# First-layer score columns of a graph-attention block: VectorE reductions against spread attention vectors instead of turned head weights

## What was changed

The attention vectors are loaded right after the adjacency. TensorE spreads them: `spread_a(h)` transposes each 128-element part, read as a 128 x 128 tile with a stride of zero, so that every partition of a PSUM bank holds a[h, :O] and a[h, O:] as rows (16 transposes in all). VectorE then multiplies the head's weights as they lie by these rows and sums along the free axis: `head_columns(h)` is four multiply-and-reduce operations of 128 x 256, which give the four columns (two halves of f, two of s) of one head; `wv_columns` keeps them. `turn_w`, `keep_wt`, `head_rows`, `keep_head_rows`, `turn_columns` and `place_a` are gone. The orders of all four engines, the waits inside TensorE's list, the order of the heads and the bank tables are new as well; some operations move to another engine: the low parts of the head weights (`wv_low`) from VectorE to GpSimd, `own_scaled` of batches 0 and 1 from VectorE to ScalarE, `x_plus_bias(1)` from VectorE to GpSimd. TensorE's list gains two groups of `warm_up(2, ...)`, products of zeros. The core of the diff, with the first parts of the orders:

```diff
-        a_z = sb("a_z", [P, H, DT, NF])
+        wv_columns = sb("wv_columns", [P, DT, NF])
         wo_columns = sb("wo_columns", [P, KT, 2])
-        head_rows_kept = sb("head_rows_kept", [NF, D])
...
+        BANK_BIAS = 0
+        BANK_SPREAD = [1, 4, 0, 1]
+        BANK_H1T = [3, 6, 4, 2]
...
             load_first()
             load_adjacency()
+            load_a_heads()
             load_wij(0)
             load_wij(1)
             load_first_bias()
             load(1)
             load(2)
             load(3)
-            load_a_heads()
             load_head(0)
...
-            def place_a(h):
-
-                pool.wait_ge(a_heads_in, 16)
-                pool.wait_ge(constants, CONST_IDENT)
-                nc.gpsimd.tensor_copy(a_z[:, h, :, :].rearrange("p f (s g) -> p f s g", g=H)[:, :, :, h], a_h[:, h, :, :]).then_inc(constants, 1)
...
             wij_low(0)
+            wij_low(1)
             rstd_1(1)
-            wij_low(1)
             x_plus_bias(0)
             rstd_1(2)
-            place_a(0)
             h1_low(1)
-            place_a(1)
-            place_a(2)
-            place_a(3)
+            x_plus_bias(1)
+            wv_low(0)
             rstd_2(0)
+            h1_low(2)
+            wv_low(1)
             rstd_1(3)
-            h1_low(2)
             rstd_2(1)
             h1_low(3)
...
-            def turn_w(h):
+            def spread_a(h):
 
                 pe.wait_ge(constants, CONST_IDENT)
-                pe.wait_ge(*head_landed(h))
-                for f in range(DT):
+                pe.wait_ge(a_heads_in, 16)
+                for s in range(2):
                     for o in range(DT):
-                        c = NF + h * D + o * P
-                        last = nc.tensor.transpose(tiles(BANK_WT[h])[:, o, f * P:(f + 1) * P], wv[:, f, c:c + P], ident[:, :])
-                last.then_inc(wt_psum, 1)
-
-            def head_rows(h):
-
-                pe.wait_ge(constants, CONST_A)
-                pe.wait_ge(wt_and_rows_kept, h + 1)
-                for o in range(DT):
-                    last = nc.tensor.matmul(head_row, a_z[:, h, o, :], wv_t[:, h * DT + o, :],
-                                            start=(h == 0 and o == 0), stop=(h == H - 1 and o == DT - 1))
-                last.then_inc(columns_psum, 1)
-
-            def turn_columns():
-
-                pe.wait_ge(wt_and_rows_kept, H + 1)
-                for f in range(DT):
-                    last = nc.tensor.transpose(head_column[:, f, :], head_rows_kept[:, f * P:(f + 1) * P], ident[0:NF, 0:NF])
-                last.then_inc(columns_psum, 1)
+                        last = nc.tensor.transpose(tiles(BANK_SPREAD[h])[:, s, o * P:(o + 1) * P],
+                                                   a_h[:, h, o, s:s + 1].to_broadcast([P, P]), ident[:, :])
+                last.then_inc(spread_psum, 1)
 
...
             warm_up(18, 0)
             turn_adjacency()
+            spread_a(0)
             gathered(0)
+            turn_h1(0)
             pe.wait_ge(degrees, 2)
-            turn_h1(0)
             spread_bias()
+            spread_a(1)
             own_products(0)
             neighbour_products(0)
             pe.wait_ge(deg_b_ready, 2)
-            turn_w(0)
-            turn_w(1)
+            spread_a(2)
             turn_h1(1)
             gathered(1)
-            turn_w(2)
-            turn_w(3)
+            pe.wait_ge(columns1_ready, 1)
+            spread_a(3)
+            pe.wait_ge(x1_ready, 1)
+            warm_up(2, 5)
             own_products(1)
-            pe.wait_ge(wt_and_rows_kept, 3)
-            head_rows(0)
-            head_rows(1)
-            head_rows(2)
-            head_rows(3)
+            neighbour_products(1)
+            pe.wait_ge(columns1_ready, 2)
+            warm_up(2, 4)
             turn_h1(2)
-            neighbour_products(1)
-            pe.wait_ge(x1_ready, 1)
+            pe.wait_ge(columns1_ready, 3)
             turn_h2(0)
-            turn_columns()
+            pe.wait_ge(x1_ready, 2)
             gathered(2)
+            features(1, 0)
             features(0, 0)
-            features(1, 0)
-            pe.wait_ge(x1_ready, 2)
+            features(2, 0)
+            pe.wait_ge(aht_lo, 3)
+            own_products(2)
...
-            def keep_wt(h):
-                act.wait_ge(wt_psum, h + 1)
-                nc.scalar.activation(wv_t[:, h * DT:(h + 1) * DT, :], tiles(BANK_WT[h]), ACT.Copy).then_inc(wt_and_rows_kept, 1)
-
-            def keep_head_rows():
-                act.wait_ge(columns_psum, H)
-                nc.scalar.activation(head_rows_kept[:, :], head_row, ACT.Copy).then_inc(wt_and_rows_kept, 1)
 
...
+            affine_1(0, 1)
             affine_1(0, 0)
-            affine_1(0, 1)
+            wij_high(0)
             h1_high(0)
             setup_degrees()
-            wij_high(0)
             wij_high(1)
+            own_scaled(0)
             aht_high(0)
             h1t_high(0)
             setup_bias()
             affine_1(1, 0)
             affine_1(1, 1)
...
+            def head_columns(h):
+
+                dve.wait_ge(spread_psum, h + 1)
+                dve.wait_ge(*head_landed(h))
+                dve.wait_ge(columns1_ready, h - 1 if h > 1 else 0)
+                for n, (f, s) in enumerate((f, s) for f in range(DT) for s in range(2)):
+                    last = nc.vector.tensor_tensor_reduce(junk[:, 4 * (h % 2) + n, :], wv[:, f, NF + h * D:NF + (h + 1) * D],
+                                                          tiles(BANK_SPREAD[h])[:, s, :], 1.0, 0.0, ALU.mult, ALU.add,
+                                                          wv_columns[:, f, s * H + h:s * H + h + 1])
+                last.then_inc(columns1_ready, 1)
+
             def head_columns_high():
-                dve.wait_ge(columns_psum, H + 1)
-                nc.vector.tensor_copy(wv_s[0][:, :, 0:NF], head_column).then_inc(columns1_ready, 1)
+                dve.wait_ge(columns1_ready, COLUMNS1)
+                nc.vector.tensor_copy(wv_s[0][:, :, 0:NF], wv_columns[:, :, :]).then_inc(columns1_ready, 1)
 
             def head_columns_low():
-                keep_low(wv_s[1][:, :, 0:NF], head_column, wv_s[0][:, :, 0:NF], columns1_ready, COLUMNS1_HI, columns1_ready)
+                keep_low(wv_s[1][:, :, 0:NF], wv_columns[:, :, :], wv_s[0][:, :, 0:NF], columns1_ready, COLUMNS1_HI, columns1_ready)
...
             adjacency_high()
             adjacency_low()
             h1_low(0)
-            own_scaled(0)
+            setup_mask()
             statistics_1(1)
+            aht_low(0)
             h1t_low(0)
-            aht_low(0)
             shift_1(1)
             statistics_1(2)
-            own_scaled(1)
-            setup_mask()
+            head_columns(0)
             first_residual(0)
+            shift_1(2)
             statistics_2(0)
-            shift_1(2)
+            head_columns(1)
+            aht_low(1)
             h1t_low(1)
-            x_plus_bias(1)
-            wv_low(0)
             statistics_1(3)
             shift_2(0)
-            wv_low(1)
-            aht_low(1)
-            layer2_columns(0)
-            layer2_columns(1)
+            head_columns(2)
+            first_residual(1)
+            head_columns(3)
+            statistics_2(1)
             head_columns_high()
+            h2t_low(0)
             shift_1(3)
             head_columns_low()
-            first_residual(1)
-            h2t_low(0)
-            statistics_2(1)
+            layer2_columns(0)
+            shift_2(1)
+            layer2_columns(1)
+            keep_f12(0)
```

More of the change, by code:

```diff
@@ L793, in _ @@
-            pe.wait_ge(hh_ready[0], 4)
+            turn_p(3, 3)
+            turn_p(1, 3)
+            pe.wait_ge(pt_lo[0], 4)
+            turn_p(2, 3)
+            pe.wait_ge(wh_lo[2], 4)
+            rows_of(2, 2)
+            head_out(0, 3)
+            pe.wait_ge(z_ready[2], 3)
             ffn_hidden(1)
             head_out(2, 3)
-            pe.wait_ge(z_ready[2], 3)
+            turn_p(4, 2)
+            pe.wait_ge(pt_lo[3], 4)
+            head_out(1, 3)
             head_out(3, 3)
-            turn_p(4, 2)
+            pe.wait_ge(hh_ready[0], 4)
@@ L1150, in _ @@
             elu_exp(4, 0)
-            elu_exp(0, 2)
             leaky(0, 3)
+            leaky(3, 3)
             features_high(0, 3)
+            normalise(3, 2)
+            pt_high(2, 2)
             leaky(1, 3)
+            out_high(0)
             elu_exp(1, 2)
-            pt_high(2, 2)
+            elu_exp(2, 2)
+            leaky(2, 3)
             probs(0, 3)
             pt_high(3, 2)
-            out_high(0)
+            leaky(4, 1)
+            probs(4, 1)
+            probs(2, 3)
@@ L1593, in _ @@
             layer2_columns_high()
             inverse(1, 0)
+            keep_f12(1)
             first_residual(2)
-            h1t_low(3)
-            keep_f12(1)
             inverse(2, 0)
-            features_low(1, 0)
             aht_low(3)
-            pt_low(1, 0)
```

(100 more changed lines are left out.)

442 lines of the change are left out of this document (195 added, 247 removed).

## The computation

```
Wh   = einsum('bnf,hfo->bhno', x, W)            # x: h after norm and ReLU; W: 4 heads, 256 x 256 each
f1   = einsum('bhno,ho->bhn', Wh, a[:, :O])     # = x @ (W[h] @ a[h, :O])
f2   = einsum('bhno,ho->bhn', Wh, a[:, O:])     # = x @ (W[h] @ a[h, O:])
e    = leaky(f1[:, :, :, None] + f2[:, :, None, :], 0.01);  e = where(adj > 0, e, -1e9)
attn = softmax(e);   h = elu(attn @ Wh)         # four heads side by side, 1024 features
# then a second layer of the same form with one head, elu, a feed-forward part, layer norm, residual
```

## The kernel as it stood

| | before |
|---|---|
| device time, median of 3 runs | 151.16 us (149.79 to 151.38) |
| time of the profiled execution | 150.69 us |
| span of the profiled execution, 8 cores | 147.2 to 147.9 us |
| TensorE (PE) busy | 138.5 us (94%), 1054 matmuls |
| VectorE (DVE) busy | 126.9 us (86%) |
| ScalarE (ACT) busy | 114.6 us (78%) |
| GpSimd (POOL) busy | 54.0 us (37%) |
| share of PE in the chain that ended last | 85% |
| mean granted clock of the 8 cores | 0.986 to 0.996 |

### One profiled run, no edit

One profiled execution on the slowest core, in us unless ns is written; L12 is line 12 of the kernel. 1 busy time (PEld: TensorE's weight loads), 2 busy tenths in 40 slices (PEclk: granted clock), 3 DMA queues, 4 the chain that ended last, 5 costly groups with the idle time before them and its releaser, 6 DMA issues.

```text
span 147.4 us, 3396 instructions; the slowest of 8 cores (147.2 to 147.9 us)
## 1 busy us (share of the span) xinstructions
PE 138.5 (94%) x1054; PEld 129.1 (88%) x1054; DVE 126.9 (86%) x394; ACT 114.6 (78%) x273; POOL 54.0 (37%) x60
## 2 busy tenths in 40 slices
PE   6989999999999999999999999999999999979950
PEld 2378967999999999999999999999999999958830
DVE  1488997999879999979999889779985999898993
ACT  4296997698999998978998989899965995175520
POOL 2139834076195200462000760229319030500532
PEclk9999999999999999999999999999999999999998
DMA  4899992000000000000000000000020000020022
GB/s 95 221 313 281 232 193 62 2 0 4 0 0 0 7 0 0 2 7 0 0 0 2 4 0 0 4 2 0 0 71 7 0 0 4 0 71 0 0 73 73
DMA packets 6708, 6.39 MB, mean 43 GB/s; under 512 B 801, under 2 KB 6562, under 8 KB 6690
## 3 DMA queue, kind: packets, MB, share of 16 engines
q1 hardware_dynamic: 6690, 6.17, 15.7%
HBM read 5.12 MB, written 1.05 MB: 42 GB/s over the span
## 4 chain that ended last, share of the span: by engine, by line
PE 85%; DVE 4%; issue 3%; ACT 3%; DMA 2%; POOL 1%; POOLq 1%; SPq 0%; ACTq 0%; DVEq 0%
PE bank L464 53%; PE bank L612 16%; PE bank L474 9%; PE bank L574 3%; PE bank L508 2%; DMA x_all<-in_x_dram 2%; PE bank L500 1%; DVE x_all L1544 1%; DVE st L1285 1%; POOLq L34 1%; POOL rs L295 1%; POOL rs L342 0%; ACT h_f L893 0%; ACT h_hi L907 0%; DVE ot_lo L1246 0%
## 5 line engine op out<-in xcount | busy, mean ns | idle before, releaser
L961 ACT ACTIVATE p_all<-z_all,negm 128x256 f32<-128x256 f32 x40 | 19.9, 503 | 1.2 <-DVE negm L1403 1.2
L950 ACT ACTIVATE z_all<-z_all,f 128x256 f32<-128x256 f32 x40 | 17.9, 502 | 1.8 <-DVE m L1393 1.8
L384 POOL TENSOR_TENSOR p_all<-p_all,rinv 128x512 f32<-128x512 f32 x7 | 8.0, 1146 | 28.2 <-DVE rinv L1419 28.2
L1393 DVE CUSTOM_DVE_ANT_0 z_all<-bank,mask 128x256 f32<-128x256 f32 x40 | 14.6, 420 | 1.7 <-issue 0.8
L1246 DVE TENSOR_TENSOR pt_lo<-bank,pt_hi 128x512 fp32r<-128x512 f32 (+1 forms) x19 | 12.3, 659 | 1.9 <-ACT pt_hi L975 1.8
L391 POOL TENSOR_TENSOR ob<-hh_all,b_r 128x512 f32<-128x512 f32 (+1 forms) x5 | 5.3, 1065 | 23.4 <-DVE hh_all L1456 14.3
L342 POOL TENSOR_TENSOR rs<-ve,neg_half 128x2 f32<-128x2 f32 x8 | 7.4, 928 | 17.4 <-DVE ve L1292 17.2
L612 PE MATMUL bank<-wo_hi,ht_hi 128*128 128x258 f32 x64 | 13.6, 293 | 0.0
L464 PE MATMUL bank<-pt_hi,wh_hi 128*128 128x256 f32 x64 | 13.4, 289 | 0.0
L612 PE MATMUL bank<-wo_lo,ht_hi 128*128 128x258 f32 x64 | 12.9, 283 | 0.0
L993 ACT ACTIVATE p_all<-bank,minus_one 128x512 f32<-128x512 f32 x16 | 10.9, 680 | 2.4 <-PE bank L464 2.4
(11 more groups left out here) (164 smaller groups left out, 431.5 us busy)
## 6 DMA issues: line engine op xcount, KB each, us to landing
z_all<-in_L_gnn_W_heads_dram SPq DMA_DIRECT2D x4, 256.0 KB, 7.5
hh_all<-in_L_gnn_W_out_dram SPq DMA_DIRECT2D x1, 1024.0 KB, 10.2
x_all<-in_x_dram SPq DMA_DIRECT2D x3, 256.0 KB, 5.7
out_dram<-x_all SPq DMA_DIRECT2D x3, 256.0 KB, 2.2
wij<-in_L_gnn_W_t_dram SPq DMA_DIRECT2D x2, 256.0 KB, 5.1
y_yg<-in_L_gnn_w_dram SPq DMA_DIRECT2D x2, 256.0 KB, 7.5
x_all<-in_x_dram SPq DMA_DIRECT2D x2, 128.0 KB, 2.8
p_all<-in_adj_t_dram SPq DMA_DIRECT2D x1, 256.0 KB, 4.5
```

The source lines that it names most:

```text
L384: nc.gpsimd.tensor_tensor(p[h], p[h], rinv[h][:, b].broadcast_to([P, NT, N]), ALU.mult).then_inc(pn_ready[h], 1)
L950: nc.scalar.activation(z[h][:, i, :], z[h][:, i, :], ACT.Prelu, bias=f1, alpha=SLOPE).then_inc(leaky_ready[h], 1)
L961: last = nc.scalar.activation(p[h][:, i, :], z[h][:, i, :], ACT.Exp, bias=m, accum_out=rsum[h][:, b, i, :])
L1393: last = nc.vector.tensor_tensor_reduce(z[h][:, i, :], tiles(BANK_ROWS[k][b])[:, h % 2, :], mask[:, i, :], 1.0, -3e38, ALU.add, ALU.max, m ...
```

## A guess before measuring

The prediction took TensorE to bound the kernel where the change acts: net saving 5.51 - 1.74 + 0.4 - 0.9 = 3.3 us, 1.0 us charged for VectorE, so 151.2 - 3.3 + 1.0 = 148.9 us, range 146.6 to 151.2.

## Measured

New time over old: 0.9918, so faster.

The changed kernel takes 0.9918 of the time of the kernel before, 95% interval 0.9892 to 0.9944: 1.2 us less, from 150.93 us to about 149.7 us. That ratio and that time are of the executions in which all cores run alike; in 15 of the changed kernel's 20 executions one or more cores came 3 us and more behind the others, so that the plain median of the 20 is 154.2 us. What made those cores late is taken up with the experiments, as far as it is known.

What follows compares the result with a forecast made beforehand.

Steps and rivals of the forecast that it cites:

- the likeliest class, faster by over 1%: Whole kernel: faster by over 1% had chance 0.64, within 1% 0.25, slower by over 1% 0.11.
- TensorE alone bounds the kernel from 13.5 us on, so every instruction taken out shortens it.: From about 13.5 us the chain runs through TensorE alone; 5.51 us taken out shortens it if other engines keep up.
- The sizes of TensorE's terms: Head weights' turns, head-row products and their turning: 5.51 us out; 16 spreading transposes: 1.74 us in.
- The first spreads fall into waits of the setup and spare 0.4 us.: At the start, the first four or so spreading transposes fall where TensorE waits for setup, sparing about 0.4 us.
- The four zero products cost 0.9 us, and VectorE's reductions 1.0 us of waits.: TensorE's four products of zeros partly fill waits, counted 0.9 us, at most 1.55; 1.0 us charged for waits on VectorE.
- VectorE keeps 2 to 3 us too much where it has no slack.: VectorE gains 8.2 us of reductions, gives back about 4.5, keeps some 2 to 3 us more where slack is little.
- The rival: VectorE becomes the bound.: First 50 us: VectorE's 8.2 us of reductions make TensorE wait over 3.3 us; about 153 us; slower by over 1%: 0.11.
- The rest of the order is worth nothing in the middle.: Remaining reordering of a packed schedule: worth nothing in the middle, plus or minus 1 us at the tail.

## Afterwards

### Why the prediction was right and wrong

The forecast was 148.9 us, 2.3 us faster, with a range of 146.6 to 151.2 us. The measured time, about 149.7 us, lies in the range and on the forecast side; the gain, 1.2 us, is half of that forecast, and the likeliest class, faster by over 1%, was missed (0.82%).

The main cause of the outcome: the change takes 3.8 us net of TensorE work (5.5 us out, 1.7 us in) out of the first 26 us, and only a lead of 1.5 us is left of it at 24 us, because ScalarE's list stood right behind TensorE's. In the trace of the changed kernel TensorE spends 1.95 us of that stretch in four products of zeros and in waits behind them, both for ScalarE. A test in the kernel before agrees: with 1.8 us of just this TensorE work left out, and nothing else changed, the longest span stayed at 148.1 us, and TensorE waited 1.2 us for ScalarE instead. Another 1.0 us of the lead goes between 24 and 129 us, and where is open. So the spans of the changed kernel are only 0.4 to 0.5 us shorter (147.6 for 148.0 us the longest, 147.0 for 147.5 us the median core), and the other 0.9 us of the measured gain lie outside the spans, between the last instruction and the end of the device time (2.1 us for 3.0 us).

That 0.9 us was in no term of the forecast: that the measured gain comes to half of the forecast one, and not to a fifth, is luck.

Point by point:

- **"TensorE alone bounds the kernel from 13.5 us on, so every instruction taken out shortens it."** This is the step that failed. The chain of waits showed TensorE because its list had no gap, and a chain names one engine even when another is nearly as full: in the kernel before, at 20 to 25 us, ScalarE was busy for 4.5 to 4.9 of 5 us, by core. The forecast went by the row of 25 to 30 us, where ScalarE had 2.76 us. The sentence held only "as long as the other engines keep up", and the one that did not was not the one looked at.
- **The sizes of TensorE's terms** (5.51 us out, 1.74 us in) were right: the spreads cost 0.44 us per four.
- **"The first spreads fall into waits of the setup and spare 0.4 us."** Wrong by 0.5 us. Eight spreads, 0.9 us of work, stand ahead of the first batch's neighbour products, so with 0.4 us spared these would have started 0.5 us later; they started 1.0 us later (14.1 for 13.1 us), and nothing was spared. The scaled copy of batch 0 moved from VectorE to ScalarE, behind the high parts of the weights, and TensorE's first turn waits for it. With the old setup put back (and GpSimd's small powers ahead of its long subtractions) these products started at 13.2 us, but the next batch's turn then waited 0.7 us, and the kernel took 0.9945 of the time before, no better than the 0.9918 of the change.
- **"The four zero products cost 0.9 us, and VectorE's reductions 1.0 us of waits."** The sum was right, 1.95 us on the core read, and the cause wrong, so that it came out is luck too. Both waits are for ScalarE. With the reductions cut to 8 of 256 elements the kernel still took 0.992 of the time before. With batch 1's turned tile taken ahead of its gathered one on ScalarE and VectorE, the first wait went and the second grew from 0.3 to 0.8 us.
- **"VectorE keeps 2 to 3 us too much where it has no slack."** VectorE was busy for 4.93 of 5 us at 25 to 30 us, but for 4.07 of 5 us at 20 to 25 us. The reductions also overlap their accumulator reads: 16 of them take 5.5 us, one every 0.34 us, where the sum of both durations said 8.2 us; the row it was read from had 6.0 us for its 16.
- **The rival: VectorE becomes the bound.** With the new columns in the old orders of the kernel before, it took 160.7 us, 6.4% more, with a 4.8 us wait of TensorE for VectorE. So the new orders are part of what makes this change pay. But some 4.1 us of that wait is time in which three VectorE reductions with both inputs in SBUF were held while GpSimd ran, and no run has the method in the old orders without that.
- **"The rest of the order is worth nothing in the middle."** Off by 1.0 us: the lead of 1.5 us at 24 us is 0.5 us at 129 us. No wait of TensorE accounts for it, and where it goes is left open.
- **What was not foreseen at all:** 15 of 21 executions of the changed kernel had a core more than 2.5 us late, so its plain median, 154.2 us, is worse than that before. In the trace of one such execution, two 128 x 2 operations of VectorE took 1.36 and 2.03 us because GpSimd's subtraction of 2.37 us, moved there by the change, was running; TensorE stood for 2.2 us, ran at 1.2 GHz after that and stood for another 1.2 us. With GpSimd's list reordered so that this cannot happen 3 of 12 executions had a late core, and with the old setup put back as well 0 of 6. These two ran on another occasion than the changed kernel, so how much of the difference is the order is not shown.

That one engine fully waits is what the Trainium skill says of this pair (SBUF — State Buffer, section "SBUF: two separate sides"): a VectorE operation in a two-port mode, or with two SBUF inputs against a GpSimd operation that reads SBUF, and a GpSimd operation share a port pair, and the one that starts first has it "for the whole instruction". The trace agrees where GpSimd started first, with 1.36 and 2.03 us for operations that take 0.17 us alone, ending within 0.1 us of GpSimd's.

### What to carry to other kernels

A full list of the bounding engine is no proof that time taken out of it comes back: look at the busy share of the second-fullest engine in the same stretch, and leave part of the work out as a test, reading the spans and not only the device time. An elementwise operation moved to GpSimd costs more than its own duration (here 2.37 us for 1.22 us on VectorE): a small VectorE operation on SBUF tiles that meets it can stand until its end, so place it where a dependency keeps the two apart. And list the spans of all cores over many executions: a schedule can be faster when its cores run alike and slower in the median.

### What the runs showed of the hardware

- A VectorE operation on 2 elements per partition between SBUF tiles took 0.15 to 0.19 us alone and up to 2.03 us when it met a running GpSimd elementwise operation. A reduction of 128 x 256 with both inputs in SBUF took 2.40 us for 0.41 us in the same way. With one input in PSUM the same kind of reduction took 0.41 us, and `aht_lo` 0.68 to 0.69 us, with GpSimd running or not.
- After TensorE stood for 2.2 us at 20.6 us its granted clock was 0.50 for 25 to 30 us. After it stood for 1.5 us at 7.8 us on one core it was 0.50 for 12 to 18 us, although TensorE was busy throughout the latter, and that core came 3 us late; on another core of the same execution a wait of 1.66 us at 8.2 us left it at 1.00. What decides between the two is not shown.
- The device time lies 1.8 to 2.1 us above the longest span in nine kernels, each within 0.2 us, and 3.0 us in the kernel before (single executions 2.2 to 3.6 us). The kernel before with eight TensorE products left out, 16 instruction records less, had the same longest span, 148.1 us, and was 1.2 us closer to it.
